# Attention and a top-2 expert layer on one core: the gathered expert rows transposed by a DMA in two 16-bit planes in place of TensorE

## The chip, the core and the metric

The kernel runs on one core of a Trainium2 chip. A core has a matrix engine (TensorE, PE in the profile, its weight loads PEld), ScalarE (ACT), VectorE (DVE), GpSimd (POOL), SyncE (SP, which issues most DMAs here), 16 DMA engines, and two on-chip memories: SBUF, which everything reads and writes, and PSUM, which TensorE writes and ScalarE and VectorE read and write. The engines run beside each other, each in its own program order, and meet in semaphores. The metric is the device time of one execution in microseconds (us), as a median over runs.

## What is computed

The input is x, 2 sequences of 512 tokens with 512 features. It is normalised, goes through a grouped-query attention with a sliding window and through a mixture of experts in which each token uses two of eight experts; both are added to x. Cut to what matters:

```python
xn = (x - mean(x)) / sqrt(var(x) + 1e-5)
# attention: 32 query heads, 8 key/value heads, head size 128, window 64
q, k, v = heads(xn @ wq.T), heads(xn @ wk.T), heads(xn @ wv.T)
s = where(causal & (i - j < 64), q @ k.T / sqrt(128), -inf)
attn = merge(softmax(s) @ v) @ wo.T
# experts: the two best of 8 by the gate's logits, one 512x512 layer each
top_idx = top_k(xn @ W_gate + b_gate, 2)
y_all = relu(einsum('bsd,edh->bseh', xn, W_e) + b_e)
ffn = take_along_axis(y_all, top_idx).mean(experts)
out = x + attn + ffn
```

All of it is float32. The kernel gets float32 accuracy out of TensorE by cutting each operand into a high and a low part (names ending in `_hi` and `_lo`, in a rounded 32-bit type): a product is three matmuls, hi x hi, hi x lo and lo x hi. Each cut takes two instructions: ScalarE copies the value into the high part, and VectorE (for weights mostly GpSimd) subtracts that from the value into the low part.

## The kernel before

**Prologue.** Eight tiles of 128 tokens are loaded and normalised by VectorE into `ring` (four buffers), transposed by TensorE, cut into `xT_hi` and `xT_lo`, and multiplied by the value weights (16 products `values(n)`, whose PSUM banks `p_item` are cut by `v_hi_half(n)` on ScalarE and `v_lo_half(n)` on VectorE into `v_new`, a ring of four, and stored by SyncE to `v_rows` in DRAM). SyncE also stores the normalised rows, `xn_store(t)` (L298), to `xn_rows` in DRAM, from where the experts' rows are gathered later. Its queue is written out by hand: the stores of tiles 0 to 3, three weight loads (L294), the value stores 0 to 3 (L305), the stores of tiles 4 and 5, and so on. `v_hi_half(n)` for n from 4 on waits until the store that used its buffer of `v_new` has landed. Meanwhile the logits are computed, each token's two experts are picked, and the 2048 pairs of token and expert are laid out in at most 23 tiles of up to 128 rows, each of one expert.

**Passes.** The main part is eight passes, one for each key/value head with its four query heads; seven run in a loop, the last is written out behind it. A pass has ten steps `s`. Step s computes the scores of unit s (eight units of 128 tokens); the probabilities of unit s-1 are transposed (`p_pt`) and multiplied by the values (`p_o`) in it, and unit s-2's output projection (`p_out`) is done. Spread over the steps are the projections of keys and queries (`item`, into `p_item`, by the table `ITEMS`).

**Experts in a pass.** Each pass also takes three of the 23 expert tiles (the last pass two). For tile c of a pass:

1. GpSimd gathers its 128 rows by an indirect DMA from `xn_rows` into a buffer of `xg` (which lies in the tensor that the profile calls `ring`).
2. At step `X_STEP` (tile 0 at step 1, tile 1 at step 3, tile 2 at step 5) TensorE transposes them, four 128x128 transposes into the PSUM bank `p_y` (L1153).
3. ScalarE's `rows_hi` (L631) copies `p_y` to `xgT_hi`, and VectorE's `rows_lo` (L890) makes `xgT_lo`. For the steps in `X_EARLY`, here step 1, both stand early in the step, else late.
4. At step `Y_STEP` (2, 4 and 7) TensorE's `expert` (L986, into `p_y`) multiplies them by the expert's weights, after waiting for `x_lo`. For the steps in `Y_AHEAD`, here step 2, the product stands right behind the scores of its step.
5. VectorE adds the bias, ScalarE applies relu and a half (`y`, L677), and GpSimd adds the rows to `y_rows` in DRAM by another indirect DMA.

Behind the last pass, `y_rows` is loaded and added to the sum of x and attention.

## Time and profile before

| | |
|---|---|
| median of 3 runs | 678.6 us (677.49 to 680.32) |
| the profiled execution, its own time | 675.49 us |
| its span in the profile | 673.6 us |
| TensorE (PE) busy | 660.4 us, 98% of the span |
| TensorE's weight loads (PEld) | 566.6 us, 84% |
| VectorE (DVE) | 394.5 us, 59% |
| ScalarE (ACT) | 341.6 us, 51% |
| GpSimd (POOL) | 304.6 us, 45% |
| granted clock of TensorE | 0.998 of full speed |
| DMA | 98.56 MB, 146 GB/s on average |

The profile is of one execution. Busy time of TensorE is modelled from starts, since its matmuls overlap; what counts is the distance from one start to the next. The idle time written behind an instruction is the idle time of its own engine just before it, with what ended it. A pass repeats every 75 us, so one of them stands for the seven of the loop.

### The profile page before, as it was taken

The numbers are of one execution on the slowest core, as the hardware profiler recorded it, in microseconds if no ns is written. First come the engines' busy times: TensorE is split into PE (matmuls) and PEld (weight loads), VectorE is DVE, ScalarE is ACT, GpSimd is POOL, SyncE is SP. The second block draws the span as 40 slices with busy tenths as digits, with TensorE's granted clock in tenths as the row PEclk, the third lists the DMA queues.
The fourth block names the chain that finished last, engine by engine and source line by source line (L and its number), as shares of the span: only waits on it lengthen the run. The fifth ranks groups of instructions, "written<-read, shape, count | busy, mean of one in ns | idle before, by whom it ended". The sixth has DMA issues, their size and how long they took to land.

```text
span 673.6 us, 11366 instructions
## 1 busy us (share of the span) xinstructions
PE 660.4 (98%) x3586; PEld 566.6 (84%) x3586; DVE 394.5 (59%) x769; ACT 341.6 (51%) x893; POOL 304.6 (45%) x282
## 2 busy tenths in 40 slices
PE   7999999999999999999999999999999999999995
PEld 6787888888888888888888888888888888888884
DVE  5746267644765367645775366635765376635773
ACT  4332366535663367526664267536664367526551
POOL 5082156522680257423680257424671248324415
PEclk9999999999999999999999999999999999999999
DMA  8776936327360636327360636337360737236144
GB/s 295 262 271 251 252 132 189 90 48 253 93 190 0 170 138 200 77 66 240 105 172 0 179 128 209 67 75 233 109 168 1 201 113 221 48 91 218 33 98 168
DMA packets 64865, 98.56 MB, mean 146 GB/s; under 512 B 5840, under 2 KB 36560, under 8 KB 64848
## 3 DMA queue, kind: packets, MB, share of 16 engines
q1 hardware_dynamic: 59072, 83.92, 39.0%
q0 software_dynamic: 5776, 14.42, 10.3%
q8 instruction: 9, 0.15, 0.1%
q14 instruction: 8, 0.07, 0.0%
HBM read 77.09 MB, written 21.23 MB: 146 GB/s over the span
## 4 chain that ended last, share of the span: by engine, by line
PE 87%; issue 4%; POOL 2%; DMA 2%; DVE 1%; SPq 1%; ACT 1%; POOLq 0%; DVEq 0%; ACTq 0%
PE p_item L986 35%; PE p_out L1168 15%; PE p_y L986 9%; PE p_out L1172 8%; PE p_o L986 6%; PE p_scores L1127 5%; PE p_pt L1140 4%; PE p_scores L1129 2%; PE p_y L1153 1%; POOL acc L535 1%; DMA v_rows<-qT_lo 1%; DMA stage<-in_we 1%; PE p_item L1039 1%; PE p_scores L1061 1%; POOL w_e_lo L428 1%
## 5 line engine op out<-in xcount | busy, mean ns | idle before, releaser
L428 POOL TENSOR_TENSOR w_e_lo<-stage,w_e_hi 128x1024 fp32r<-128x1024 f32 x47 | 120.4, 2766 | 100.2 <-ACT w_e_hi L553 100.2
L657 ACT ACTIVATE ring<-ring,nmax 128x96 f32<-128x96 f32 x256 | 93.0, 369 | 28.1 <-DVE nmax L933 28.1
L986 PE MATMUL p_item<-xT_hi,w_q_hi 128*128 128x512 f32 x256 | 103.5, 404 | 0.0
L1168 PE MATMUL p_out<-w_o_hi,oT_hi 128*128 128x512 f32 x256 | 102.4, 400 | 0.8 <-ACT oT_hi L670 0.8
L1168 PE MATMUL p_out<-w_o_lo,oT_hi 128*128 128x512 f32 x256 | 100.0, 391 | 0.0
L986 PE MATMUL p_item<-xT_lo,w_q_hi 128*128 128x512 f32 x256 | 100.0, 391 | 0.0
L986 PE MATMUL p_item<-xT_hi,w_q_lo 128*128 128x512 f32 x256 | 100.0, 391 | 0.0
L434 POOL TENSOR_TENSOR carry<-iota_e 128x1 f32<-128x1 f32 x69 | 21.3, 309 | 173.9 <-ACT y L677 163.5
L670 ACT CAST oT_hi<-p_o 128x512 fp32r<-128x512 f32 x64 | 37.5, 587 | 115.3 <-PE p_o L986 115.3
L711 DVE TENSOR_TENSOR qT_lo<-p_item,qT_hi 128x512 fp32r<-128x512 f32 x64 | 43.9, 689 | 69.2 <-ACT qT_hi L563 69.1
L884 DVE TENSOR_TENSOR acc<-p_out,acc 128x512 f32<-128x512 f32 x64 | 44.0, 688 | 55.9 <-PE p_out L1172 55.9
L1172 PE MATMUL p_out<-w_o_hi,oT_lo 128*128 128x512 f32 x256 | 68.6, 390 | 0.0
L563 ACT CAST qT_hi<-p_item 128x512 fp32r<-128x512 f32 x64 | 37.0, 581 | 49.9 <-PE p_item L986 49.9
L1127 PE MATMUL p_scores<-kT,qT_hi 128*128 128x192 f32 x256 | 59.2, 302 | 0.0
L641 ACT CAST pT_hi<-p_pt 128x512 fp32r<-128x512 f32 x64 | 37.8, 590 | 41.6 <-PE p_pt L1140 41.6
L901 DVE TENSOR_TENSOR oT_lo<-p_o,oT_hi 128x512 fp32r<-128x512 f32 x64 | 44.0, 688 | 24.3 <-ACT oT_hi L670 24.3
L1129 PE MATMUL p_scores<-kT,qT_lo 128*128 128x96 f32 x256 | 57.7, 231 | 0.0
L986 PEld LDWEIGHTS p_item<-xT_hi,w_q_lo 128*128 128x128 f32 x256 | 48.1, 188 | 10.7
L1172 PEld LDWEIGHTS p_out<-w_o_hi,oT_lo 128*128 128x128 f32 x256 | 48.1, 188 | 10.5
L1168 PEld LDWEIGHTS p_out<-w_o_hi,oT_hi 128*128 128x128 f32 x256 | 48.1, 188 | 10.1 <-DVE acc L884 0.9
L1168 PEld LDWEIGHTS p_out<-w_o_lo,oT_hi 128*128 128x128 f32 x256 | 48.1, 188 | 9.4
L986 PE MATMUL p_o<-pT_hi,v 128*128 128x256 f32 x256 | 56.0, 282 | 0.0
(175 smaller groups left out, 1493.1 us busy)
## 6 DMA issues: line engine op xcount, KB each, us to landing
stage<-in_we SPq DMA_DIRECT2D x46, 512.0 KB, 4.2
stage<-in_wq SPq DMA_DIRECT2D x16, 512.0 KB, 4.4
v<-v_rows SPq DMA_DIRECT2D x32, 256.0 KB, 3.2
stage<-in_wo SPq DMA_DIRECT2D x16, 512.0 KB, 7.4
be_b<-in_be SPq DMA_DIRECT2D x23, 256.0 KB, 3.8
v_rows<-qT_hi SPq DMA_DIRECT2D x16, 256.0 KB, 2.7
v_rows<-qT_lo SPq DMA_DIRECT2D x16, 256.0 KB, 3.5
v<-v_rows SPq DMA_DIRECT2D x32, 128.0 KB, 3.2
```

What stands on the lines that cost most here:

```text
L428: nc.gpsimd.tensor_tensor(lo_ap, staged(name), F(hi_ap), ALU.subtract).then_inc(w_split, 1)
L641: nc.scalar.copy(pT[0][:, :, :, :].rearrange("p j h q -> p (j h q)"), p_pt[:, :]).then_inc(pt_hi, 1)
L657: e = nc.scalar.activation(pr[:, s % 2, c, :], pr[:, s % 2, c, :], ACT.Exp, bias=nmax[:, s % 2, c:c + 1], scale=1.0, accum_out=rsum[:, s % ...
L670: nc.scalar.copy(oT[0][:, :, :].rearrange("p h (c q) -> p c h q", c=4), p_o[:, :].rearrange("p (c h q) -> p c h q", c=4, h=HG)).then_inc(o ...
L711: nc.vector.tensor_tensor(qT[1][:, b, :, n, :], src[:, :].rearrange("p (j q) -> p j q", j=NQ), F(qT[0])[:, b, :, n, :], ALU.subtract).then ...
L884: nc.vector.tensor_tensor(acc[:, u, :], p_out[:, :], acc[:, u, :], ALU.add).then_inc(out_acc, 1)
L901: nc.vector.tensor_tensor(oT[1][:, :, :].rearrange("p h (c q) -> p c h q", c=4), p_o[:, :].rearrange("p (c h q) -> p c h q", c=4, h=HG), F ...
L986: ins = nc.tensor.matmul(out_ap, a, b, start=(n == 1), stop=(n == 3 * len(terms)))
L1127: nc.tensor.matmul(p_scores[:, c, :, 0:KW], q_hi, kT_both[:, :, b, keys], start=True, stop=False, skip_group_check=True)
L1129: ins = nc.tensor.matmul(p_scores[:, c, 1, 0:KW], q_lo, kT[0][:, b, keys], start=False, stop=True, skip_group_check=True)
L1168: nc.tensor.matmul(p_out[:, :], oT[0][:, h, :], w_o[n][:, h, :], start=(h + n == 0), stop=False)
L1172: ins = nc.tensor.matmul(p_out[:, :], oT[1][:, h, :], w_o[0][:, h, :], start=False, stop=(h == HG - 1))
```

## The change

The rows of an expert's tile are no longer transposed by TensorE. A float32 is taken as two 16-bit halves. In the prologue ScalarE takes each normalised tile apart, in two copies, into two planes of 16 bits (`planes_of`; all low halves of a row, then all high halves), and SyncE stores these planes in `xn_rows` in place of the float32 rows. The gather is the same size as before. Then ScalarE issues a DMA that transposes the gathered 128 x 1024 halves into `planes[0]` in SBUF (`rows_transposed`, L672, behind a one-element copy that takes its waits). At `X_STEP` ScalarE's `rows_hi` joins the two planes into float32 in `planes[1]` (two copies with a stride of two, each waited for), copies the result to PSUM (`p_y`), where VectorE reads it as before, and copies it to `xgT_hi`. The DMA is issued at the ends of steps 0, 2 and 4 (`X_ISSUE`), a step ahead of the joining. `X_EARLY` is empty now: tile 0's `rows_hi` and `rows_lo` stand late in step 1.

```diff
-X_EARLY = (1,)
+X_EARLY = ()
 Y_AHEAD = (2,)
 X_STEP = {1: 0, 3: 1, 5: 2}
+X_ISSUE = {0: 0, 2: 1, 4: 2}
...
             def xn_store(t):
-                sp.wait_ge(ln_xn, t + 1)
-                sp.dma_start(xn_rows[t * P:(t + 1) * P, :], ring[:, t % 4, :]).then_inc(xn_kept[t % 4], 16)
+                sp.wait_ge(planes_made, 2 * t + 2)
+                sp.dma_start(xn_rows[t * P:(t + 1) * P, :], planes[t % 2][:, :]).then_inc(xn_kept[t % 4], 16)
...
             def gather(g, c):
...
-                pool.wait_ge(x_mm, tile(g, 0) if c < 2 else tile(g, 1))
+                pool.wait_ge(x_hi, tile(g, 0) if c < 2 else tile(g, 1))
...
+            def planes_of(t):
+
+                act.wait_ge(ln_xn, t + 1)
+                if t >= 2:
+                    act.wait_ge(xn_kept[t % 4 - 2], 16 * (t // 4) + 16) if t % 4 >= 2 else act.wait_ge(xn_kept[t % 4 + 2], 16 * (t // 4))
+                halves = ring[:, t % 4, :].bitcast(u16).rearrange("p (n h) -> p n h", h=2)
+                for h in range(2):
+                    nc.scalar.copy(planes[t % 2][:, h * DM:(h + 1) * DM], halves[:, :, h]).then_inc(planes_made, 1)
+
...
             def rows_hi(g, s, last):
 
                 if tile_at(X_STEP, s, last) is not None:
-                    act.wait_ge(x_mm, tile(g, X_STEP[s]) + 1)
-                    nc.scalar.copy(xgT[0][:, :, :].rearrange("p k c -> p (k c)"), p_y[:, :]).then_inc(x_hi, 1)
+                    c = X_STEP[s]
+                    act.wait_ge(xt_in, g * (16 * MP) + 16 * (c + 1))
+                    joined = planes[1][:, :].rearrange("p (a c h) -> p a c h", a=KC, h=2)
+                    whole = planes[1][:, :].bitcast(fp32)
+                    nc.scalar.copy(joined[:, :, :, 0], xgT_planes[:, 0:KC, :]).then_inc(x_low, 1)
+                    act.wait_ge(x_low, g * MP + c + 1)
+                    nc.scalar.copy(joined[:, :, :, 1], xgT_planes[:, KC:2 * KC, :]).then_inc(x_joined, 1)
+                    act.wait_ge(x_joined, g * MP + c + 1)
+                    nc.scalar.copy(p_y[:, :], whole)
+                    nc.scalar.copy(xgT[0][:, :, :].rearrange("p k c -> p (k c)"), whole).then_inc(x_hi, 1)
+
+            def rows_transposed(g, s, last):
+
+                if tile_at(X_ISSUE, s, last) is not None:
+                    c = X_ISSUE[s]
+                    buf = XG_BUF[c]
+                    per = XG_BUF.count(buf)
+                    act.wait_ge(xg_in[buf], g * (16 * per) + 16 * (XG_BUF[:c].count(buf) + 1))
+                    act.wait_ge(x_hi, tile(g, c))
+                    nc.scalar.copy(tmp[:, c:c + 1], sd[:, c:c + 1])
+                    nc.scalar.dma_start(xgT_planes, xg[:, buf, :].bitcast(u16), transpose=True).then_inc(xt_in, 16)
...
                 if t >= 4:
                     dve.wait_ge(ln_t, t - 3)
-                    dve.wait_ge(xn_kept[t % 4], 16)
+                    dve.wait_ge(planes_made, 2 * (t - 3))
...
-                    if tile_at(X_STEP, s, last) is not None:
-
-                        c = X_STEP[s]
-                        buf = XG_BUF[c]
-                        per = XG_BUF.count(buf)
-                        pe.wait_ge(xg_in[buf], g * (16 * per) + 16 * (XG_BUF[:c].count(buf) + 1))
-                        pe.wait_ge(y_relu, tile(g, c))
-                        for k in range(KC):
-                            ins = nc.tensor.transpose(p_y[:, k * P:(k + 1) * P], xg[:, buf, k * P:(k + 1) * P],
-                                                      ident[:, :])
-                        ins.then_inc(x_mm, 1)
```

Three places in ScalarE's program, before and after. The first is step 1 of a pass, from the transposed probabilities (`pT_hi`) to the output's high part (`oT_hi`). Before:

```order
L641 CAST pT_hi<-p_pt 128x512
L630 REGISTER_ALU
L631 CAST xgT_hi<-p_y 128x512
L650 REGISTER_ALU
L553 CAST w_o_hi<-stage 128x1024
...
L657 ACTIVATE ring,rsum<-ring,nmax 128x96 x4
L558 REGISTER_ALU
L563 CAST qT_hi<-p_item 128x16x32
L670 CAST oT_hi<-p_o 128x4x4x32
```

After:

```order
L682 CAST pT_hi<-p_pt 128x512
L691 REGISTER_ALU
L558 CAST w_o_hi<-stage 128x1024
...
L698 ACTIVATE ring,rsum<-ring,nmax 128x96 x4
L563 REGISTER_ALU
L568 CAST qT_hi<-p_item 128x16x32
L653 REGISTER_ALU
L656 COPY planes<-planes 128x512
L658 COPY planes<-planes 128x512
L660 COPY p_y<-planes 128x512
L661 CAST xgT_hi<-planes 128x512
L711 CAST oT_hi<-p_o 128x4x4x32
```

The copy to `xgT_hi` stood second in the step; now it stands behind the weights' high parts, the four exponentials and an item, with three copies ahead of it. The second place is the end of step 2 and step 3, with tile 1. Before:

```order
L677 ACTIVATE y<-p_y 128x512
L552 REGISTER_ALU
L553 CAST w_e_hi<-stage 128x1024 x2
L641 CAST pT_hi<-p_pt 128x512
L655 REGISTER_ALU
L657 ACTIVATE ring,rsum<-ring,nmax 128x96 x4
L558 REGISTER_ALU
L563 CAST qT_hi<-p_item 128x16x32
L630 REGISTER_ALU
L631 CAST xgT_hi<-p_y 128x512
```

After:

```order
L558 CAST w_e_hi<-stage 128x1024 x2
L669 ISA
L671 COPY tmp<-sd 128x1
L672 DMA_TRANSPOSE planes<-ring 128x8x128
L682 CAST pT_hi<-p_pt 128x512
L696 REGISTER_ALU
L698 ACTIVATE ring,rsum<-ring,nmax 128x96 x4
L563 REGISTER_ALU
L568 CAST qT_hi<-p_item 128x16x32
L656 COPY planes<-planes 128x512
L658 COPY planes<-planes 128x512
L660 COPY p_y<-planes 128x512
```

The transposing DMA is issued between the weights' high parts and step 3's `pT_hi`, and only five computing instructions and an item's copy stand between its issue and the first copy that needs it. The third place is the prologue, from the high part of the first value product (`qT_hi`, the profile's name for `v_new`) to the last group of square roots (`sd`, four wide). Before:

```order
L571 CAST qT_hi<-p_item 128x512
L576 ACTIVATE sd<-ve 128x2
L571 CAST qT_hi<-p_item 128x512 x2
L580 CAST xT_hi<-p_y 128x4x128
L580 CAST xT_hi<-p_out 128x4x128
L571 CAST qT_hi<-p_item 128x512
L576 ACTIVATE sd<-ve 128x4
```

After:

```order
L590 COPY planes<-ring 128x512 x2
L576 CAST qT_hi<-p_item 128x512
L581 ACTIVATE sd<-ve 128x2
L590 COPY planes<-ring 128x512 x2
L576 CAST qT_hi<-p_item 128x512 x2
L594 CAST xT_hi<-p_y 128x4x128
L594 CAST xT_hi<-p_out 128x4x128
L590 COPY planes<-ring 128x512 x2
L576 CAST qT_hi<-p_item 128x512
L590 COPY planes<-ring 128x512 x2
L581 ACTIVATE sd<-ve 128x4
```

The planes of tile 3, which SyncE's fourth row store now waits for, are made behind the high part of value product 3.

## Rows read from the trace of the kernel before

**Rows 1.** One pass: busy us (instructions) by engine, clock, DMA share, GB/s.

```profile
241.70:316.87 75.17, 75.17 (x409) 64.64 (x409) 44.26 (x83) 40.64 (x109) 35.12 (x29) 1.00 0.46 131
```

**Rows 2.** TensorE's timeline, steps 1 and 2: start us, duration us, line, what, count.

```profile
316.27 0.60 PE L1153 MATMUL p_y<-ident,ring 128*128 128x128 f32 x4
316.63 0.48 PE L986 MATMUL p_item<-xT_hi,w_q_hi 128*128 128x512 f32 x1
...
320.18 0.25 PE L1127 MATMUL p_scores<-kT,qT_hi 128*128 128x192 f32 x1
...
321.01 0.46 PE L986 MATMUL p_y<-w_e_hi,xgT_hi 128*128 128x512 f32 x1
```

**Rows 3.** ScalarE's timeline, step 1.

```profile
316.95 0.59 ACT L631 CAST xgT_hi<-p_y 128x512 fp32r<-128x512 f32 x1
317.43 2.01 ACT L553 CAST w_o_hi<-stage 128x1024 fp32r<-128x1024 f32 x2
...
320.77 0.58 ACT L563 CAST qT_hi<-p_item 128x512 fp32r<-128x512 f32 x1
```

**Rows 4.** TensorE's timeline, step 3 and the product of step 4.

```profile
331.82 0.60 PE L1153 MATMUL p_y<-ident,ring 128*128 128x128 f32 x4
...
332.48 0.40 PE L1168 MATMUL p_out<-w_o_lo,oT_hi 128*128 128x512 f32 x1
332.72 0.40 PE L1168 MATMUL p_out<-w_o_hi,oT_hi 128*128 128x512 f32 x1
...
336.96 0.48 PE L986 MATMUL p_y<-w_e_hi,xgT_hi 128*128 128x512 f32 x1
```

**Rows 5.** ScalarE by form: xcount, busy us, mean ns, idle before.

```profile
L553 ACT CAST w_k_hi<-stage 128x512 fp32r<-128x512 f32 x8 | 5.0, 625 | 0.0
...
L576 ACT ACTIVATE sd<-ve 128x2 f32<-128x2 f32 x2 | 0.4, 204 | 5.3 <-DVE ve L740 5.3
```

**Rows 6.** VectorE's timeline, step 1.

```profile
318.64 0.68 DVE L890 TENSOR_TENSOR xgT_lo<-p_y,xgT_hi 128x512 fp32r<-128x512 f32 x1
```

**Rows 7.** ScalarE's timeline, steps 0, 2 and 3.

```profile
313.56 0.57 ACT L563 CAST qT_hi<-p_item 128x512 fp32r<-128x512 f32 x1
...
328.92 1.99 ACT L553 CAST w_e_hi<-stage 128x1024 fp32r<-128x1024 f32 x2
...
333.20 0.60 ACT L631 CAST xgT_hi<-p_y 128x512 fp32r<-128x512 f32 x1
```

**Rows 8.** DMA issues: out<-in, queue, xcount, KB each, median us to landing.

```profile
v<-v_rows SPq DMA_DIRECT2D x32, 256.0 KB, 3.2
...
acc<-in_x SPq DMA_DIRECT2D x8, 256.0 KB, 8.3
...
out<-acc SPq DMA_DIRECT2D x8, 256.0 KB, 2.0
```

**Rows 9.** SyncE's queue, prologue: start us, us of an issue.

```profile
7.66 1.63 SPq L323 DMA_DIRECT2D bg_b<-in_bg  x1
...
20.86 0.45 SPq L294 DMA_DIRECT2D stage<-in_wq  x1
```

**Rows 10.** ScalarE's timeline, step 5 (brackets: idle us before, releaser).

```profile
276.24 0.59 ACT L670 CAST oT_hi<-p_o 128x512 fp32r<-128x512 f32 x1 [2.14 <-PE p_o L986]
```

**Rows 11.** Chain that ended last, prologue: start us, us, what.

```profile
20.47 0.34 SPq L298
...
22.82 7.22 DMA v_rows<-qT_lo
30.04 0.02 issue
```

**Rows 12.** ScalarE's timeline, prologue.

```profile
24.38 0.59 ACT L571 CAST qT_hi<-p_item 128x512 fp32r<-128x512 f32 x1 [2.04 <-PE p_item L986]
...
30.12 0.59 ACT L571 CAST qT_hi<-p_item 128x512 fp32r<-128x512 f32 x1 [4.05 <-DMA v_rows<-qT_lo]
```

**Rows 13.** TensorE's timeline, prologue.

```profile
31.58 0.47 PE L986 MATMUL p_item<-w_e_hi,xT_hi 128*128 128x512 f32 x1 [0.92 <-DVE qT_lo L717]
```

More of the change, by code:

```diff
@@ L97, in build @@
     fp32, f32r, bf16 = mybir.dt.float32, mybir.dt.float32r, mybir.dt.bfloat16
-    u32, i32 = mybir.dt.uint32, mybir.dt.int32
+    u32, i32, u16 = mybir.dt.uint32, mybir.dt.int32, mybir.dt.uint16
     ALU = mybir.AluOpType
@@ L102, in build @@
     SCALE = float(HD) ** -0.5
-    xn_rows = nc.dram_tensor("xn_rows", (ROWS + P, DM), fp32, kind="Internal").ap()
+    xn_rows = nc.dram_tensor("xn_rows", (ROWS + P, 2 * DM), u16, kind="Internal").ap()
     y_rows = nc.dram_tensor("y_rows", (ROWS + P, DM), fp32, kind="Internal").ap()
@@ L146, in build @@
         y = sb("y", [P, DM])
+        planes = [sb(f"planes{i}", [P, 2 * DM], u16) for i in range(2)]
+        xgT_planes = planes[0][:, :].rearrange("p (a c) -> p a c", c=P)
         be_b = sb("be_b", [P, DM])
@@ L218, in build @@
         cleared = sem("cleared")
+        planes_made = sem("planes_made")
         ln_var, ln_sd, ln_xn = sem("ln_var"), sem("ln_sd"), sem("ln_xn")
@@ L236, in build @@
         xg_in = [sem("xg_in0"), sem("xg_in1")]
-        x_mm, x_hi, x_lo = sem("x_mm"), sem("x_hi"), sem("x_lo")
+        xt_in, x_low, x_joined = sem("xt_in"), sem("x_low"), sem("x_joined")
+        x_hi, x_lo = sem("x_hi"), sem("x_lo")
         y_mm, y_bias, y_relu = sem("y_mm"), sem("y_bias"), sem("y_relu")
@@ L324, in _ @@
             sp.wait_ge(cleared, 1)
-            sp.dma_start(xn_rows[ROWS:ROWS + P, :], y[:, :]).then_inc(pad_kept, 16)
+            sp.dma_start(xn_rows[ROWS:ROWS + P, :], y[:, :].bitcast(u16)).then_inc(pad_kept, 16)
             xn_store(0)
@@ L497, in gather @@
                 held()
-                nc.gpsimd.indirect_dma_start(xg[:, XG_BUF[c], :], None, xn_rows,
+                nc.gpsimd.indirect_dma_start(xg[:, XG_BUF[c], :].bitcast(u16), None, xn_rows,
                                              bass.IndirectOffsetOnAxis(ap=idx[c][:, 0:1], axis=0)
@@ L595, in _ @@
             hi("v3", pre_arrived("v3"))
+            planes_of(0)
             v_hi_half(0)
             root(1)
+            planes_of(1)
             v_hi_half(1)
@@ L601, in _ @@
             x_hi_half(3)
+            planes_of(2)
             v_hi_half(3)
+            planes_of(3)
             root(2)
@@ L608, in _ @@
             x_hi_half(5)
+            planes_of(4)
+            planes_of(5)
             v_hi_half(6)
@@ L613, in _ @@
             x_hi_half(7)
+            planes_of(6)
+            planes_of(7)
             hi("q1", pre_arrived("q1"))
@@ L682, in a_pass @@
                             hi(name, arrived(g, name, last))
+                    rows_transposed(g, s, last)
                     if s == 3 and not last:
@@ L821, in _ @@
             dve.wait_ge(consts, 1)
-            for s in range(4):
-                dve.wait_ge(xn_kept[s], 16 * (T // 4))
+            dve.wait_ge(planes_made, 2 * T)
             dve.wait_ge(ln_t, T)
@@ L976, in _ @@
         def _(pe):
-            for signal in (s_mm, pt_mm, o_mm, out_mm, x_mm, y_mm):
+            for signal in (s_mm, pt_mm, o_mm, out_mm, y_mm):
                 pe.sem_inc(signal, FREE)
```

## The prediction

> **What bounds the kernel now.** I read the page's engine table first, then the windows of single passes, the waits of TensorE, and last the timelines of one pass. The windows settle it: in a pass of 75.17 us TensorE is busy all 75.17 at full clock, while ScalarE has 40.64 and VectorE 44.26 [rows 1]. The passes are bound by TensorE's own work. So a matmul taken away shortens the pass by its start-to-start time, and a wait of TensorE lengthens the pass by its whole length; nothing else in a pass counts until it makes TensorE wait. What the reader is to see in the timelines is therefore one comparison per expert tile: when TensorE reaches the product (`expert`), and when `xgT_lo`, for which it waits, is there. For tile 0 the product starts at 321.01 behind the scores of step 2 [rows 2]; `xgT_hi` started at 316.95 [rows 3] and `xgT_lo` at 318.64, so it was done at 319.32 [rows 6], 1.7 us early. That margin exists because the copy stands second in step 1. The prologue is bound otherwise, by a store (below).
>
> **What is removed.** Four transposes per tile on TensorE. Tile 0: from the first transpose to the next product is 316.63 - 316.27 = 0.36 us [rows 2]. Tile 1: from the first transpose to the second `p_out` matmul is 332.48 - 331.82 = 0.66, of which 332.72 - 332.48 = 0.24, one matmul's ordinary distance, stays; 0.42 goes [rows 4]. Tile 2 stands ahead of `p_out` like tile 1: 0.42. A pass gains 1.20 us, seven passes 8.4, the last (two tiles) 0.78: 9.2 us in all, if TensorE never waits.
>
> **What is added to ScalarE, tile 0.** Four operations on 128x512 in place of one. The nearest row for an SBUF source is the copy to `w_k_hi`, 0.625 us [rows 5]. The two joins are each waited for, so each costs 0.62 and a hand-off of 0.03 (the chain shows pieces of 0.02 between a landing and its user [rows 11]); the copy to `p_y` is followed at the pitch of two neighbouring copies, 317.43 - 316.95 = 0.48 [rows 3]; the last takes 0.62. Chain: 0.65 + 0.65 + 0.48 + 0.62 = 2.40 us. Then `xgT_lo`, 0.68 [rows 6] and two hand-offs: 0.74. Bounds, since no row shows 16-bit operands with a stride: four operations at the 0.48 pitch, 2.0; the joins at twice 0.62, 3.6. I take 2.40, the operand types of the nearest row being closer than either.
>
> Where it stands decides. With the early copy gone ScalarE reaches the item's copy of step 1 at 320.77 - 0.48 = 320.29, and the first join at 320.29 + 0.48 = 320.77 [rows 3]. `x_lo` is signalled at 320.77 + 2.40 + 0.74 = 323.91. TensorE, 0.36 earlier, has its scores behind it at 321.01 - 0.36 = 320.65 [rows 2]. It waits 3.26 us in step 2. Nothing covers that: behind the product stand the transposes of the probabilities and `p_out`, in order. What else waits behind ScalarE's chain, `oT_hi` and on VectorE `oT_lo`, is needed by `p_out` only behind the product, so it comes in time. The DMA itself is hidden here: it is issued behind the item's copy that ends at 313.56 + 0.57 = 314.13 [rows 7], 6.6 us ahead of the join, and an ordinary 256 KB transfer lands in 3.2 [rows 8].
>
> **Tile 1.** All of the pass is now 3.26 - 0.36 = 2.90 late. ScalarE ends the weights' high parts at 328.92 + 1.99 + 2.90 = 333.81 [rows 7], makes the one-element copy, 0.20 [rows 5], and issues the DMA at 334.01. An issue from SyncE's queue takes 0.45, at the most 1.63 [rows 9]; I take 0.45. So ScalarE is 0.65 later, and the join could start at 333.20 + 2.90 + 0.65 = 336.75 [rows 7]. The landing is not in the trace. The nearest rows, transfers of the same 256 KB, run from 2.0 over 3.2 to 8.3 us [rows 8]; I take 3.5, a little over the in-loop median, because weight loads share the engines. It lands at 337.51, later than 336.75, so ScalarE stands waiting 0.76, with `oT_hi` of step 3 and the key weights queued behind it. `x_lo`: 337.51 + 2.40 + 0.74 = 340.65. TensorE wants it at 336.96 + 2.90 - 0.42 = 339.44 [rows 4]: a wait of 1.21. With a landing of 2.0 the chain starts at 336.75 and the wait is 0.45; with 5.0 it is 2.71.
>
> The Trainium skill speaks on both sides of this landing, which no run here shows. Advanced Engine Details and Errata, section X-Bar Transpose (TRN2), says that transposing DMAs are as fast as ordinary ones; by that the 3.2 of the row would do. VectorE: DVE Perf Modes, section The three transpose paths, gives 1309 ns for one 128x128 block of 16 bits through the DMA against 390 ns on TensorE, and advises TensorE where PSUM is a fit target; eight such blocks one after another would make, as an estimate by that page, 10.5 us, and the sum would be about 850 (2.2 us more at each of the 23 waits than in the rival with a landing of 8.3, below).
>
> **Tile 2.** Its product comes in step 7, so its own chain is covered, but ScalarE is held in step 5: 0.65 for copy and issue, 0.76 for the landing, 1.92 for the three more operations (2.40 less the one that was there), 3.3 us in all, against 2.14 us of idle time ahead of `oT_hi` of step 5 [rows 10] and some in the next step. I put 0.5 us on the probabilities coming late in step 7 (bounds 0 with a landing of 2.0, 2.5 with 5.0).
>
> **Passes.** One pass: 3.26 + 1.21 + 0.50 - 1.20 = +3.77; seven: +26.4. The last pass: 3.26 + 1.21 - 0.78 = +3.7; its end goes through the rows of its second tile, so the loss counts there too.
>
> **Prologue.** ScalarE makes 16 more copies. Most fall into its idle time, but SyncE's queue now waits for them. Before, the fourth row store goes out at 20.47, then three weight loads, then the value store that lands at 22.82 + 7.22 = 30.04 [rows 11], for which ScalarE waited 4.05 us at 30.12 [rows 12]; TensorE goes on at 31.58 after only 0.92 idle [rows 13]. After, that row store waits for the planes of tile 3, two copies behind the value copy that starts at 24.38 [rows 12]: 24.38 + 0.48 + 0.48 + 0.62 = 25.96. Store, loads and value stores behind it move by 25.96 + 0.03 - 20.47 = 5.5 us, and TensorE with them, as it has nothing else to do there. Bounds: 0, if a quieter queue lands the store sooner, and 7. Later planes lie in idle time of ScalarE that exceeds them. VectorE's wait for the planes of a buffer replaces one for a store that landed later, and costs nothing.
>
> **Sum.** 26.4 + 3.7 + 5.5 = +35.6 us on the profiled execution's 675.5 gives 711.1. That execution lies 3.1 under the median of the runs, 678.6, so on the median's scale it is 714.2; I predict 714 us.
>
> **Rivals.**
>
> *The transposition lands late.* A landing of 8.3, as the slowest row of that size [rows 8]. Tile 0: issue at 314.13 + 0.20, landing 322.63, 1.86 behind the join: a wait of 5.12. Tile 1 (pass 4.76 late): issue 335.87, landing 344.17, `x_lo` 347.31, wanted at 341.30: 6.0. Tile 2: 5.3. A pass +15.2, in all 106 + 10 + 5.5 = 122: 801 us. For it: 16-bit elements, a path the trace has no row of, and weight loads under way at the same time. Against it: the row of 8.3 is of eight loads issued together in the prologue, and the 32 value loads of the same size in the passes land in a median of 3.2 [rows 8].
>
> *The joins run at the pitch and the landing is short.* Chain 2.0, landing 2.0, prologue half hidden: waits of 2.85 and 0.05 in a pass, none for tile 2, so +1.7 x 7 + 2.1 + 2.7 = +17: 695 us.
>
> *TensorE's saving is what counts.* ScalarE is idle for nearly half of a pass [rows 1], so the added 2 to 3 us per tile could find room and the 9.2 us would be net: 678.6 - 9.2 + 5.5 = 675, or 669 with the prologue hidden too. The point from which it decides: in step 2 `x_lo` must come within about half a microsecond of 320.65, so the whole chain of 3.14 us must shrink below 0.4, or the join must start 2.7 us earlier than the program puts it. ScalarE's free time lies behind the chain (in step 2), not ahead of it, and I see nothing that moves it.
>
> **How the numbers follow.** The forecast (tile 0 late, tile 1 a little, the landing under some 5 us): 0.78. The late landing: 0.13. The pitch case: 0.06. The saving: 0.03. The range goes from 699, near the pitch case, to 748: with a landing of 5.0 a pass is 3.26 + 2.71 + 2.5 - 1.2 = +7.3, the last +5.2, giving 678.6 + 51 + 5 + 5.5 = 740, and an issue of 1.63 in place of 0.45 adds about 1 us in each pass. Joins of twice the time come out inside it as well. What a measurement of this kernel can tell from no change is about 0.5%, 3.4 us. Faster by more: 0.03; within: 0.01; slower by more: 0.96.
>
> **What would show it.** Right: in the profile after, TensorE's longest wait is for `xgT_lo`, 23 times, about 3.2 us for eight of them and 1.2 for the next eight; ScalarE waits for the transposing DMA in steps 3 and 5 but not in step 1; a pass takes about 79 us; TensorE has a gap of some 6 us near 31 us of the span; `p_y <- ident` is gone. Wrong: a landing of more than 6 us (ScalarE then waits in step 1 too), joins far from 0.62, no gap in the prologue, or an issue that holds ScalarE for microseconds, which would delay `pT_hi` in steps 3 and 5 and show as TensorE waiting for the probabilities.

## The result, and the profile after

The changed kernel takes 750.74 us (median of 4 runs, 747.58 to 751.99) beside 678.05 us of the kernel before (4 runs, 674.05 to 680.32): 1.1073 times as long, 95% interval 1.1039 to 1.1106. The loss is 72.7 us where 35.6 was forecast, and the time lies 2.7 us above the forecast range. The profiled execution after has a span of 745.8 us; its counterpart before had 673.6, so the two traces differ by 72.2 us, which is what has to be accounted for.

The waits of TensorE after (what it waited for: us in all, times, longest):

```profile
PE p_y L1027 <- DVE xgT_lo L931: 41.7, 16, 3.6
PE p_pt L1181 <- DVE ring L996: 7.5, 10, 1.1
PE p_item L1027 <- DVE qT_lo L759: 6.5, 1, 6.5
PE p_item L1027 <- DVE w_e_lo L765: 3.5, 1, 3.5
```

The waits are those that the prediction named: `xgT_lo` ahead of the products of tiles 0 and 1 (16 times), the probabilities (`ring`) in the steps behind tile 2, and the store gap of the prologue, 6.5 us in place of the 0.92 of [rows 13]. Together they grew by 41.7 + (7.5 - 0.9) + (6.5 - 0.9) + (3.5 - 2.5) = 54.9 us. Less the 9.2 at which the prediction reckons the transposes that TensorE no longer makes, that is 45.7 of the 72.2. The rest stands in another column. Windows after (us, busy and count of PE, PEld, DVE, ACT, POOL, granted clock, DMA share, GB/s): one pass, which answers [rows 1]; the head and the rest of tile 0's product in it; tile 1's product:

```profile
344.63:427.88 83.25, 76.09 (x397) 64.62 (x397) 44.05 (x83) 46.87 (x120) 35.08 (x29) 0.98 0.51 128
359.32:360.58 1.26, 1.26 (x5) 1.05 (x6) 1.23 (x3) 0.00 (x0) 0.00 (x0) 1.00 0.00 0
360.58:364.14 3.56, 3.56 (x12) 2.77 (x11) 0.89 (x2) 0.00 (x0) 0.00 (x0) 0.52 0.00 0
379.23:382.09 2.86, 2.86 (x13) 2.36 (x14) 2.79 (x7) 0.71 (x2) 1.29 (x1) 1.00 0.65 213
```

The pass takes 83.25 us where it took 75.17 [rows 1]. TensorE is busy 76.09 of it, 0.9 *more* than before, though it does less: from 360.58 to 364.14 its clock is granted at half, 1.2 in place of 2.4 GHz. In its timeline the same place looks like this:

```profile
359.32 0.50 PE L1027 MATMUL p_y<-w_e_hi,xgT_hi 128*128 128x512 f32 x1 [3.54 <-DVE xgT_lo L931]
...
360.35 0.40 PE L1027 MATMUL p_y<-w_e_lo,xgT_hi 128*128 128x512 f32 x1
360.58 0.53 PE L1027 MATMUL p_y<-w_e_hi,xgT_lo 128*128 128x512 f32 x1
360.91 0.63 PE L1027 MATMUL p_y<-w_e_hi,xgT_hi 128*128 128x512 f32 x1
361.34 0.63 PE L1027 MATMUL p_y<-w_e_lo,xgT_hi 128*128 128x512 f32 x1
```

The engine stood still for 3.54 us, the first matmuls follow each other at 0.23 us, and from 360.9 on at 0.43. Added up over stretches of a tenth of a microsecond (TensorE's busy time in each, times one less the granted clock), it loses 1.7 us at half clock behind each of the eight waits for tile 0 (2.7 in one pass) and behind two of the eight for tile 1, 17.9 us in the passes. In the prologue it loses 5.6, 23.5 in all. Before, the only half clock was in the last 3 us of the span. So the books close: 45.7 + 23.5 = 69.2 of 72.2 us. The rest, 3.0 us, fits what a run below shows of a restart (0.2 us more than the wait itself, for 16 waits in the passes alone).

ScalarE's side, after: tile 0's chain, which answers [rows 3], and the issue and landing of tile 1's DMA, which answer [rows 4, 7] (start us, duration us, line, what; in brackets idle us before and releaser):

```profile
355.80 0.77 ACT L656 COPY planes<-planes 128x512 uint16<-128x512 uint16 x1
356.60 0.77 ACT L658 COPY planes<-planes 128x512 uint16<-128x512 uint16 x1
357.40 0.59 ACT L660 COPY p_y<-planes 128x512 f32<-128x512 f32 x1
357.93 0.61 ACT L661 CAST xgT_hi<-planes 128x512 fp32r<-128x512 f32 x1
...
368.34 1.25 ACTq L672 DMA_TRANSPOSE planes<-ring  x1
...
370.76 0.20 ACT L671 COPY tmp<-sd 128x1 f32<-128x1 f32 x1
...
375.71 0.78 ACT L656 COPY planes<-planes 128x512 uint16<-128x512 uint16 x1 [2.36 <-DMA planes<-ring]
```

The joins cost 0.77 us each. The DMA is issued at 368.34, 2.4 us *ahead* of the one-element copy that stands before it in the program, and joins wait for it until 375.71. All 23 landings after (us from issue to landing, least, median, most):

```profile
DMA to landing us min/median/max: 3.6/6.0/7.4
```

In the prologue SyncE's queue shows the shift (four row stores, then the value store whose landing ends the gap; [rows 11] has them at 20.47 and 22.82). The value store goes out 9.5 us later: value product 3 is 4.0 us late already (its high part starts at 28.42 for 24.38 [rows 12]), behind the early wait of 3.5 us and its half clock, and the other 5.5 are the planes, as forecast:

```profile
14.80 15.59 SPq L303 DMA_DIRECT2D xn_rows<-planes  x4
...
32.36 0.67 SPq L310 DMA_DIRECT2D v_rows<-qT_lo  x1
```

### The profile page after: what moved, and what is told of

Its sections match the earlier page's. It is cut to its first block, busy times and chain, and to the rows that moved or that the text cites. A ratio compares the mean times of both kernels' runs of the same rounds, so it can differ in the third digit from the quotient of the medians.

```text
span 745.8 us, 11324 instructions
## 1 busy us (share of the span) xinstructions
PE 678.2 (91%) x3494; PEld 574.1 (77%) x3494; DVE 393.4 (53%) x769; ACT 397.6 (53%) x1001; POOL 304.0 (41%) x282
## 4 chain that ended last, share of the span: by engine, by line
PE 52%; DMA 16%; ACT 13%; issue 7%; DVE 6%; POOL 2%; SPq 2%; ACTq 1%; POOLq 0%; DVEq 0%
PE p_item L1027 21%; DMA planes<-ring 12%; PE p_y L1027 11%; PE p_out L1198 8%; PE p_out L1202 4%; ACT ring L698 3%; PE p_o L1027 3%; ACT planes L658 2%; ACT planes L656 2%; PE p_pt L1181 2%; DVE xgT_lo L931 2%; ACT xgT_hi L661 2%; DMA stage<-in_we 2%; ACT w_o_hi L558 2%; POOL acc L540 1%
## 5 line engine op out<-in xcount | busy, mean ns | idle before, releaser
L1027 PE MATMUL p_y<-w_e_hi,xgT_hi 128*128 128x512 f32 x92 | 44.6, 484 | 41.7 <-DVE xgT_lo L931 41.7
L979 DVE TENSOR_TENSOR pT_lo<-p_pt,pT_hi 128x512 fp32r<-128x512 f32 x64 | 43.8, 684 | 39.1 <-ACT pT_hi L682 39.1
L568 ACT CAST qT_hi<-p_item 128x512 fp32r<-128x512 f32 x64 | 37.0, 578 | 48.7 <-PE p_item L1027 48.7
L1027 PEld LDWEIGHTS p_y<-w_e_hi,xgT_hi 128*128 128x128 f32 x92 | 20.3, 220 | 48.4 <-DVE xgT_lo L931 39.6
L558 ACT CAST w_e_hi<-stage 128x1024 fp32r<-128x1024 f32 x48 | 48.9, 1054 | 14.3 <-DMA stage<-in_we 11.0
```

Of the source, the lines that this page charges most:

```text
L558: nc.scalar.copy(hi_of[name], staged(name)).then_inc(v_whole if name in VEC else w_hi, 1)
L979: nc.vector.tensor_tensor(pT[1][:, :, :, :].rearrange("p j h q -> p (j h q)"), p_pt[:, :], F(pT[0])[:, :, :, :].rearrange("p j h q -> p (j ...
L1027: ins = nc.tensor.matmul(out_ap, a, b, start=(n == 1), stop=(n == 3 * len(terms)))
```

## The experiments

**Theory.** TensorE pays for a wait twice: its length, and, where the wait is long, 1.7 us or more at half clock behind it. The landing of the transposing DMA depends on what else moves at that time. **Rivals.** The half clock has another cause (the DMAs, ScalarE's added work); the wait of tile 1 comes from ScalarE's copies; the loss in the prologue is not the store order.

**e1: the prologue's part alone.** Before, plus:

```diff
-                sp.wait_ge(ln_xn, t + 1)
+                sp.wait_ge(planes_made, 2 * t + 2)
```

with `planes_of` in ScalarE's prologue as in the change.

> The kernel before, with only the prologue's part of the change: ScalarE makes the two planes of each row tile and SyncE's row store waits for them (it still stores the 32-bit rows; the passes are those of before). Theory (a wait of TensorE costs its length and, where it is long, a stretch at half clock behind it): +5.5 for the store order and +2.5 for the half clock behind the gap, so 678 + 8 = 686 us, with the gap near 41 us of the span and a granted clock near 0.5 behind it. Rival 1 (a wait costs its length only): 683.5. Rival 2 (the 4 us that the profile after lies late already ahead of the store belong to the planes too): 690. In all of them the passes stay at 75.2 us.

Measured: 686.81 us beside 678.51, ratio 1.0107 (1.0073 to 1.0142). Its row of TensorE's waits, and two windows that begin where the gap ends:

```profile
PE p_item L1007 <- DVE qT_lo L736: 6.3, 1, 6.3
```

```profile
36.80:38.00 1.20, 1.20 (x3) 1.01 (x4) 0.69 (x1) 1.20 (x3) 0.21 (x1) 0.50 0.98 376
37.00:42.00 5.00, 5.00 (x12) 3.91 (x13) 3.15 (x5) 3.76 (x8) 3.87 (x17) 0.50 0.43 164
```

The gap is there, and half clock behind it, which costs 2.6 us. The value store goes out at 28.13 for 22.82, 5.3 us later. The planes in the prologue cost 8.3 us by the medians. The half clock behind the earlier wait of 3.5 us (at 13.64 us of the span after) is absent here, so I do not put it down to the change. It comes and goes: e6 below, whose prologue is that of the kernel before, has it behind a wait of 2.5 us, and the kernel before does not behind the same wait.

**e4: value stores ahead of row stores 2 and 3**, the rest as after:

```diff
             xn_store(1)
-            xn_store(2)
-            xn_store(3)
...
             for n in range(4):
                 v_store(n)
+            xn_store(2)
+            xn_store(3)
```

> The changed kernel with SyncE's order in the prologue changed: value stores 0 to 3 go out ahead of the row stores of tiles 2 and 3, so they no longer stand behind the planes of tile 3. Theory: the gap of 6.5 us near 41 us of the span closes to about 1, and with it the half clock behind it goes: 5.5 + 2.5 less, 742 us. Rival 1 (a wait costs its length only): 744.5. Rival 2 (the value store is late for another reason, such as ScalarE's own copies): 750, the gap stays.

Measured: 743.54 us, ratio 1.0951 (1.0887 to 1.1016). The value store whose landing ended the gap is issued at 24.56 and not at 32.36, the gap is gone from the waits, and pass 0 starts at 84.53 of the span where it started at 95.19 after, 10.7 us earlier. The total is only 7.2 us lower. In seven of the eight passes half clock now stands for about 7 us, where five of eight had 3.5 (22.4 us lost in the passes, 17.9 after), and the waits in the passes are 1.7 us longer in all. The store order was the cause of the gap. The half clock in the passes moved the total by 4.5 us though no edit touched them.

**e2: TensorE kept busy through tile 0's wait:**

```diff
                     if s in Y_AHEAD:
+                        pe.wait_ge(item_out, nth(g, 1, 2) + 1)
+                        for n in range(14):
+                            nc.tensor.matmul(p_item[1][:, :], w_q[0][:, 0, n % KC, :], xT[0][:, n % KC, 0:512],
+                                             start=True, stop=True)
                         expert(g, s, last)
```

> The changed kernel with 14 products of 128x512 that nobody uses (3.0 us of work), put on TensorE in step 2 ahead of tile 0's product, where it now waits 3.5 us for xgT_lo. Theory (the half clock follows from TensorE standing still): the product behind is back at 0.21 to 0.24 us a matmul, 2.8 us in place of 4.35, and the transposes behind it at full clock; 1.9 us less in each pass, 750 - 8 x 1.9 = 735 us. Rival 1 (the clock falls for another cause, such as more power drawn by the DMAs and the other engines, or by chance): 750 or more, with granted clock still near 0.5 behind the product's start. Rival 2 (the products get in the way of the joins or of xgT_lo): above 750.

Measured: 740.12 us, ratio 1.0870 (1.0808 to 1.0931): 10.6 us less than the change, not 15. Tile 0's product ran at full clock in all passes. But its chain is no shorter, ScalarE and the DMAs run as before, and tile 1's wait grew in the seven passes of the loop from a mean of 1.8 us to 2.4. Behind that wait the half clock now stood in every pass but the last, even where the wait was the shortest (its row of the timeline, and the window behind it):

```profile
214.15 0.71 PE L1027 MATMUL p_y<-w_e_hi,xgT_hi 128*128 128x512 f32 x1 [1.64 <-DVE xgT_lo L931]
```

```profile
214.15:218.00 3.85, 3.85 (x10) 3.06 (x11) 3.37 (x7) 1.68 (x7) 1.28 (x1) 0.56 0.84 267
```

**e3: tile 1's DMA a step earlier.**

```diff
-X_ISSUE = {0: 0, 2: 1, 4: 2}
+X_ISSUE = {0: 0, 1: 1, 4: 2}
```

> The changed kernel with tile 1's transposing DMA issued in step 1 (behind tile 0's last copy) in place of step 2. Theory (tile 1's wait is the landing of 6 us where 3.5 was forecast): the join of tile 1 no longer waits for the DMA (2.4 us), TensorE's wait ahead of tile 1's product falls from 2.6 to some 0.3 us, and the pass by 2.3: 750 - 8 x 2.3 = 732 us. Rival 1 (ScalarE's longer copies make tile 1's wait, not the landing): 748 to 750, the wait for xgT_lo moves to ScalarE's own work and stays over 2 us. Rival 2 (a transposing DMA lands later when it meets the weight loads of another step): the wait for it stays over 1 us, some 742.

Measured: 735.85 us, ratio 1.0837 (1.0780 to 1.0894). No wait for tile 1's `xgT_lo` is left; a pass is 81.2 us in the mean where it was 83.0 after. The 732 us expected had taken the wait of one pass, 2.6, for all eight; their mean was 1.7. The landing itself is the finding. First tile 1's DMA of the pass shown above, after, issued at 368.34: its landing, SyncE's queue in the same microsecond, what the two transfers of 256 KB among those loads took to land, and the window of its flight:

```profile
DMA to landing us min/median/max: 7.4/7.4/7.4
```

```profile
368.10 0.33 SPq L373 DMA_DIRECT2D be_b<-in_be  x1
368.69 0.33 SPq L376 DMA_DIRECT2D stage<-in_wkv  x1
369.27 5.10 SPq L376 DMA_DIRECT2D stage<-in_wq  x2
```

```profile
be_b<-in_be SPq DMA_DIRECT2D x1, 256.0 KB, 4.1
stage<-in_wkv SPq DMA_DIRECT2D x1, 256.0 KB, 6.8
```

```profile
368.34:375.74 7.40, 7.40 (x44) 6.44 (x43) 4.47 (x9) 5.04 (x16) 6.11 (x5) 1.00 0.89 159
```

Then the one of e3 issued at 351.68, its landing and its window:

```profile
DMA to landing us min/median/max: 3.1/3.1/3.1
```

```profile
351.68:354.78 3.10, 2.35 (x6) 1.87 (x7) 2.86 (x5) 0.54 (x2) 0.00 (x0) 0.50 0.44 85
```

The same 256 KB take 3.1 us in each of e3's eight passes, and 5.9 to 7.4 in each of the eight after, where the bias, the key weights and the first query weights leave beside them (DMA share 0.44 and 0.89, the last figure but one). The ordinary transfers beside it are slow too.

**e5: e2 and e3 together.**

> The changed kernel with both edits: 14 unused products ahead of tile 0's product, and tile 1's transposing DMA a step earlier. In the run with the unused products alone the half clock left tile 0's product and came behind tile 1's wait instead; here that wait is gone too. Theory (a wait of TensorE of 2 us and more brings a stretch of half clock of 3.4 us, which costs 1.7): no wait over 1.2 us is left in the passes, so the 17 us that the run with the earlier DMA alone lost at half clock come back: 736 - 17 = 719 us. Rival 1 (the half clock has another cause and goes to any other place): 736 or more, still about 1.7 to 3.4 us lost at half clock in each pass. Rival 2 (waits of 1.05 us ahead of the transposes of the probabilities are enough for it): about 736 - 8.

Measured: 717.86 us, ratio 1.0592 (1.0529 to 1.0655). TensorE's longest waits in the passes:

```profile
PE p_pt L1185 <- DVE ring L996: 7.7, 8, 1.1
...
PE p_y L1027 <- DVE xgT_lo L931: 2.6, 8, 0.4
...
PE p_out L1202 <- DVE acc L925: 2.4, 2, 1.3
```

No half clock is left in any pass. Idle time of TensorE filled with useless work, and one DMA issued earlier, give back 33 of the 73 us.

**e6 and e7: the kernel before, with a wait made on purpose** ahead of tile 0's product; no DMA transposes, no planes, no joins. e6 is the first line, e7 all of it:

```diff
-X_EARLY = (1,)
+X_EARLY = ()
...
                     act.wait_ge(x_mm, tile(g, X_STEP[s]) + 1)
+                    for n in range(3 if s == 1 else 0):
+                        nc.scalar.copy(idle[:, :], xg[:, 0, :]).then_inc(idled, 1)
+                        act.wait_ge(idled, g * 3 + n + 1)
```

> The kernel before, with the copy of tile 0's transposed rows behind the item of step 1 in place of ahead of it, as the change has it, and nothing else (TensorE still transposes, no DMA, no joins). Working: copy 320.8 to 321.4, xgT_lo at 322.1, wanted at 321.0: a wait of 1.1 us in each of 8 passes. Theory (a short wait costs its length alone): 678 + 9 = 687 us, granted clock 1.00. Rival (any wait of TensorE brings the stretch of half clock): 678 + 8 x 2.8 = 700.

> As the run before it (the kernel before, tile 0's copy behind the item), with three copies of 128x512 into a tile that nobody reads ahead of it on ScalarE, each waited for, 0.77 us each: the wait ahead of tile 0's product becomes 1.1 + 2.3 = 3.4 us, as in the changed kernel, but with no transposing DMA, no 16-bit copies and no planes in the prologue. Theory (the half clock follows from TensorE standing still for that long, whatever it waits for): 678 + 8 x (3.4 + 1.7) = 719 us, granted clock 0.5 for 3.4 us in each pass behind the wait. Rival (the half clock comes with the DMA's or ScalarE's added work): 678 + 8 x 3.4 = 705, clock 1.00.

Measured: e6 690.20 us, ratio 1.0198 (1.0154 to 1.0242); e7 712.58, ratio 1.0509 (1.0455 to 1.0562). The row of the waits in e6, the same in e7, and of e7 the windows of two passes' products behind the same wait of 2.91 us:

```profile
PE p_y L986 <- DVE xgT_lo L890: 10.9, 8, 1.4
```

```profile
PE p_y L991 <- DVE xgT_lo L895: 23.4, 8, 3.0
```

```profile
262.92:266.00 3.08, 3.08 (x7) 2.48 (x8) 2.12 (x4) 0.00 (x0) 0.00 (x0) 0.50 0.00 0
342.79:345.59 2.80, 2.80 (x12) 2.31 (x13) 2.12 (x4) 0.00 (x0) 0.00 (x0) 1.00 0.00 0
```

In e6 eight waits of 1.35 us or a little more, no half clock in the passes, and each pass 1.56 us longer: the length and 0.2 for starting again. In e7, with nothing of the change in it and no DMA moving in either window, half clock stands behind five of the eight waits of 2.91 to 2.99 us and costs 10.9 us in all; three such waits had none. That the standstill brings it is shown; which of two equal waits gets it is not something these runs settle. e7 came out 6.4 us under its expectation, 3.8 because the waits were 2.9 and not 3.4 us, 2.7 because the half clock cost 10.9 and not 8 x 1.7.

**e8: every wait that the traces show taken out.** Store order of e4; tile 0's DMA issued in step 8 of the pass before, its joins in step 0; tile 1's DMA in step 1, tile 2's behind step 4's exponentials; `xgT_lo` read from SBUF:

```diff
-                    nc.scalar.copy(p_y[:, :], whole)
...
-                    nc.vector.tensor_tensor(xgT[1][:, :, :].rearrange("p k c -> p (k c)"), p_y[:, :],
+                    nc.vector.tensor_tensor(xgT[1][:, :, :].rearrange("p k c -> p (k c)"), planes[1][:, :].bitcast(fp32),
```

> The changed kernel with every wait taken out that the traces show: value stores 0 to 3 ahead of the row stores of tiles 2 and 3; tile 0's transposing DMA issued in step 8 of the pass before and its joins in step 0; tile 1's DMA in step 1, tile 2's right behind the exponentials of step 4; xgT_lo taken from the joined rows in SBUF, so that the copy to PSUM falls away; the first expert weights' high parts behind step 0's exponentials. Theory (the transposes removed from TensorE were worth 9.2 us all along, and what the change lost were waits and half clock): no wait for xgT_lo, none over 1 us in the passes, clock 1.00, prologue 1.4 us longer: 678.5 - 9.2 + 1.4 = 671 us. Rival 1 (the weights' low parts, made later now, take the place of the wait): about 1 us in a pass, 679. Rival 2 (the transposing DMAs' landings still run into the chain): 690 and more.

Measured: 710.44 us, ratio 1.0499 (1.0455 to 1.0543), a miss of 39 us. A pass of the loop was 79 us, with no half clock behind pass 0. `xgT_lo` is waited for by 0.2 us at most, but VectorE itself is late behind tile 2:

```profile
PE p_pt L1191 <- DVE ring L1006: 14.7, 16, 4.3
PE p_out L1208 <- DVE acc L935: 11.7, 7, 1.7
```

because one subtraction, both of whose operands now lie in SBUF, took 3.7 us in each of the seven passes, beside GpSimd's two `w_e_lo`, and ended 0.55 us behind the second (VectorE's timeline, then GpSimd's):

```profile
372.50 3.73 DVE L941 TENSOR_TENSOR xgT_lo<-planes,xgT_hi 128x512 fp32r<-128x512 f32 x1 [0.78 <-ACT xgT_hi L661]
```

```profile
370.36 5.32 POOL L433 TENSOR_TENSOR w_e_lo<-stage,w_e_hi 128x1024 fp32r<-128x1024 f32 x2
```

In tile 0 the same instruction begins 0.1 us ahead of GpSimd's next one and takes 0.68 us, as from PSUM.

**e9: that edit alone**, on the changed kernel (with the wait for `x_lo` that it needs ahead of the joins).

> The changed kernel with the copy of the joined rows to PSUM left out: VectorE makes xgT_lo from the joined rows in SBUF. Theory 1 (the copy is 0.53 us of each chain and nothing else): waits ahead of the products 0.5 us shorter, 750.7 - 8 x 1.1 = 742 us, xgT_lo still 0.69 us. Theory 2, from the run with the joins moved ahead, where xgT_lo from SBUF took 1.35 and 3.73 us beside GpSimd's w_e_lo and 0.68 where GpSimd was idle (two operands in SBUF make VectorE wait for GpSimd, and the copy to PSUM is what keeps them apart): xgT_lo over 1 us wherever GpSimd makes low parts at that time, and the waits of tiles 0 and 1 no shorter than now: 750 or more.

Measured: 743.68 us, ratio 1.0971 (1.0922 to 1.1021), near what Theory 1 gave, but in part by luck: tile 0's wait is 0.5 us shorter (3.0 for 3.54), tile 1's is not (2.0 for 1.7 in the mean), as its DMA landed in 6.0 to 8.6 us. Theory 2 is not wrong, only idle here: in tiles 0 and 1, whose chains are waited for, GpSimd has nothing to do when `xgT_lo` is made (0.69 us, 16 times); in tile 2, seven times beside the end of a `w_e_lo`, it took 0.72 to 1.93 us. All 23 (ns least, median, most; first and last start):

```profile
L931 DVE TENSOR_TENSOR xgT_lo<-planes,xgT_hi x23: 691/693/1933, 109.3 to 708.2; 128x512 fp32r<-128x512 f32 x23
```

So the copy to PSUM costs its 0.5 us ahead of tile 0, where ScalarE's chain is what TensorE waits for, and is a way around GpSimd where GpSimd is at work: in e10, which has the copy again, the subtraction took 0.68 to 0.69 us in all 23 tiles, a `w_e_lo` under way beside tile 1's.

**e10, e11, e12: the DMA transpose without waits.** The copy to PSUM is back. Joins and copies are apart, so that no step of ScalarE holds `oT_hi` or the exponentials (e10: joins in steps 0, 2, 5, copies in 0, 3, 6). e11 moves tile 0's copies to step 1 and tile 2's DMA behind the weights of step 4, and treats pass 0 apart; e12 holds pass 0's output weights back until its first DMA has landed. The tables of e11:

```diff
-X_STEP = {1: 0, 3: 1, 5: 2}
-X_ISSUE = {0: 0, 2: 1, 4: 2}
+X_STEP = {1: 0, 3: 1, 6: 2}
+X_JOIN = {0: 0, 2: 1, 5: 2}
+X_ISSUE = {1: 1, 4: 2}
...
+                    if s == 8 and not last:
+                        transposed(g + 1, 0)
```

> The run with the joins moved ahead once more, with its own new waits taken out: the copy to PSUM is back (VectorE's xgT_lo from PSUM); joins and copies are apart, joins in steps 0, 2, 5 and copies in steps 0, 3, 6, so that oT_hi of step 5 does not stand behind them; tile 1's DMA in step 0, pass 0's first DMA two items earlier; one of the first two expert weights ahead of step 0's exponentials. Theory (the removed transposes are worth 1.2 us in a pass where no wait replaces them): xgT_lo 0.69 us again, no wait over 0.5 us in the passes, a pass of 74 to 74.7 us, prologue 1 to 3 us longer: 678 - 7 + 2 = 673 us. Rival 1 (ScalarE's 2.2 us more per tile keep the probabilities late in steps 3 to 7 wherever the joins stand): passes of 75.5 to 77, 685 to 695. Rival 2 (landings of 7 us beside the weight loads): a wait for planes on ScalarE, 680 and more.

> The run with joins and copies apart once more, with its three remaining waits addressed: in pass 0, whose first transposing DMA took 14.9 us beside the loads of the values and weights and held TensorE for 8 us (with 5 us lost at half clock), the joins stand at the end of step 1, in the other passes in step 0 with the copies in step 1; tile 2's DMA is issued behind the key and query weights of step 4, not ahead of them. Theory (where nothing new is waited for, the removed transposes are worth 1.2 us in a pass): a pass of 74.0 to 74.7 us in place of 75.2, and pass 0 no longer than 2 us more: 676 - 6 + 3 = 670 to 674 us, faster than the kernel before by 0.3 to 0.9%. Rival (some other wait takes each gain, since ScalarE is now the engine with no slack in steps 0 to 4): passes of 75 us or more, 677 to 682 us.

> The run before it with pass 0's wait addressed: SyncE holds the output weights' load of pass 0 back until tile 0's transposing DMA has landed (in later passes that wait is long met), and ScalarE makes pass 0's joins in step 1 ahead of the output weights' high parts. Theory: the landing falls from 14.7 us to 10 or less, the 3.0 us wait of pass 0 and the 1.7 us lost at half clock behind it go, the other passes stay at 74.24 us: 676.5 - 4.5 = 672 us, about 0.992 of the kernel before. Rival 1 (the landing is held by the loads of the values and expert weights that stay, 14 us as now): 674 to 677. Rival 2 (the output weights come late and TensorE waits for w_o_lo in step 2 of pass 0 instead): 676 and more.

Measured: e10 686.02 us, ratio 1.0117 (1.0049 to 1.0184), passes of 75.1; e11 676.46 us, ratio 0.9979 (0.9959 to 1.0000); e12 675.30 us beside 678.29, ratio 0.9940 (0.9919 to 0.9962). All three are slower than expected (673, 670 to 674, 672). e12 still beats both kernels, the one before by 0.6%. One pass of e11, from tile 0's product to the next:

```profile
325.91:400.16 74.25, 74.25 (x398) 63.48 (x398) 43.96 (x82) 45.53 (x121) 35.15 (x30) 1.00 0.56 142
```

TensorE waits for nothing in it, the clock is full, and it is 0.92 us shorter than the 75.17 of [rows 1]: three quarters of the 1.20 that the removed transposes were reckoned at. What is left is pass 0, where the first DMA flies beside twelve value loads and the weights. It landed after 14.8 us in e10 and held ScalarE (first row) and so TensorE; in e12 it landed after 13.0, where 10 or less was expected, and the wait sat in front of the probabilities (second row), since the expert weights, which ScalarE waited for, came no earlier than that; the time is what its Rival 1 gave:

```profile
95.37 0.76 ACT L592 COPY planes<-planes 128x512 uint16<-128x512 uint16 x1 [8.48 <-DMA planes<-ring]
```

```profile
PE p_pt L1207 <- DVE ring L1022: 5.6, 2, 4.8
```

## Why the prediction was wrong

The direction and the places of the waits were right; the time was not, and one rule it rested on was false. The traces miss the sum by 36.6 us (72.2 against 35.6): 23.5 at half clock, 10.1 in waits longer than forecast, and 3.0 that fit the restarts. Without the half clock the loss would have been 48.7 us, about 727 on the median's scale, inside the range. Point by point:

- **"A wait of TensorE lengthens the pass by its whole length; nothing else in a pass counts": wrong, and the largest error.** It held the clock of [rows 1] at 1.00 for a program that no longer keeps TensorE busy. The 23.5 us at half clock, a term that the sum does not have, are 64% of the miss. e7 shows the half clock with none of the change, e5 shows it gone with the waits. Of the 23.5, 2.9 lie behind the early wait, where half clock comes and goes.
- **Tile 0's wait: right in mechanism and nearly in size.** 3.54 for 3.26 us. The difference is the joins, 0.77 to 0.78 for 0.62 each; the copy to `p_y` took a pitch of 0.53 for 0.48. The DMA is hidden there, as said: landings of 3.6 to 4.7.
- **Tile 1: the landing was mis-sized, and a second error covered most of it.** The median of ordinary transfers [rows 8] stood in for a flight beside weight loads: 5.9 to 7.4 us came, 6.5 in the mean, for 3.5. Against that, the issue was taken to follow ScalarE's copies, and it went out 2.4 us ahead of them. So the wait was 1.1 to 2.6, 1.7 in the mean, for 1.21. "A landing of more than 6 us" had been named as a sign against the forecast, with joins waiting in step 1 too; it came in steps 3 and 5 alone.
- **The issue.** 1.25 us for 0.45, inside its bounds, and no ScalarE compute stands idle for it after: it overlapped work already queued. Where nothing is queued it does cost its length (e10's ScalarE stood 1.3 us for it in step 4, in the mean of seven).
- **Tile 2.** The probabilities cost 6.6 us over the kernel, 0.9 in a pass, for 0.5.
- **Prologue: right in its cause and length** (a shift of 5.5 us forecast, 5.3 in e1, a gap 5.6 longer after), short of the half clock behind it (2.7) and of the 1.0 by which the early wait grew.
- **The rival of the saving** was put at 0.03 with the condition that the chain start 2.7 us earlier; e11 and e12 meet that condition by moving it a whole step, and then most of the saving does count. As the change was made, nothing of it could.
- **The signs.** "23 times" for the wait on `xgT_lo` did not follow from its own sum, which has tile 2 covered: it came 16 times. A pass took 83.0 us in the mean for "about 79".

The rival of the late landing had the right place but took 8.3 us for every flight, and tile 0's landed in 3.6 to 4.7; it came to 801 us.

A quiet transposing DMA landed in 3.1 us, ordinary 256 KB value loads in a median of 3.2. Advanced Engine Details and Errata, section X-Bar Transpose (TRN2), in the Trainium skill, says that transposing DMAs are as fast as ordinary ones; these rows agree. The estimate of 10.5 us from VectorE: DVE Perf Modes, section The three transpose paths, in the Trainium skill, one block after another, does not hold: the eight blocks landed in 3.1 us. What went with the long landings here was the traffic beside the flight (DMA share 0.89 for 0.44).

## What to carry to other kernels

Where TensorE is busy all the time at full clock, a wait that you add costs its length, 0.2 us for the restart, and, as waits of 1.64 us and more showed here, often a stretch at half clock; size all three, and suspect the clock whenever the books don't close. Take a DMA's duration from a row that flies beside the same traffic, not from a median over quiet and busy flights. Work moved off the bound engine pays only once its whole replacement chain stands a step ahead of its use, on engines that have the room there.

## What was not expected of the hardware

- The granted clock falls to half in the middle of a pass behind waits of 1.64 to 3.6 us, and comes back after 3.5 or 7: 1.7 us lost each time, up to 3.0 in some passes. Waits of 1.35 us in e6 and up to 1.3 in e5 brought none. Length alone does not decide it: of tile 1's waits after, one of 1.79 was followed by half clock and one of 2.57 was not, and in e3 one of 3.19 was not.
- A transposing DMA of 256 KB landed in 3.1 us where little else moved (e3, tile 1), in 5.7 to 7.4 where it left together with loads (after, tiles 1 and 2), and in 13 to 15 beside the value and weight loads at the start of pass 0 (e10 to e12).
- A DMA on ScalarE's queue can leave 2.4 us ahead of the copies that stand before it in the program.
- A VectorE subtraction took 0.68 us with one operand in PSUM, and 0.7 to 3.7 with both in SBUF: where GpSimd had begun a low part earlier, it ended about 0.55 us behind GpSimd. SBUF — State Buffer, section SBUF: two separate sides, in the Trainium skill, says that for such forms whichever of the two engines starts first holds a shared port for its whole instruction and the other waits; the 3.7 agree.
- ScalarE's copy of 128x512 of 16 bits with a stride on the writing side took 0.77 us; with the stride on the reading side, in the prologue, 0.64.
